# Attention scores from three rounded products, with keys split per head and a longer pipeline

### What is the reference?

```python
q = _rope(_rmsnorm(x @ Wq.T, q_norm_w), pos)        # 32 heads of 128
k = _rope(_rmsnorm(x @ Wk.T, k_norm_w), pos)        # 8 heads of 128
v = x @ Wv.T
k_all = concat([k_cache[block_table], k], axis=1)   # 512 + 32 keys
v_all = concat([v_cache[block_table], v], axis=1)
scores = einsum('bqhd,bkhd->bhqk', q, k_all) * SCALE
scores = where(valid, scores, -1e30)
probs = softmax(scores)
o = einsum('bhqk,bkhd->bqhd', probs, v_all)
x = x + o @ Wo.T
x = x + einsum('bct,bcd->bdt', x, weights[condition])
```

### What does the change do?

The scores are formed from rounded parts (`float32r`): GpSimd writes `k_hi`, the rounded keys of one head, VectorE writes `k_lo`, the remainder, ScalarE writes `q_hi` for four units at once and VectorE `q_lo`. TensorE then forms hi x hi, hi x lo and lo x hi for each half of 272 keys, six matmuls of one pass in place of two float32 matmuls. `k_hi` and `k_lo` have two slots. The transposes and value products come one unit later in TensorE's step (4 and 5 behind, from 3 and 4), the reciprocal one later (4 from 3), and `pn` on GpSimd two later (6 from 4), behind the new cast in the same step. `prob` has eight buffers and `pn` four. ScalarE's exponential moves ahead of its copies in the step.

```diff
@@ -36,6 +36,7 @@
 
 PLACES = NPP + 2
 GROUP = 4
+EVERY = 1
 TOK = B * S
 TILES = TOK // P
 BT = P // S
@@ -586,14 +587,18 @@
     s = Scope(nc)
     sb, sem = s.sb, s.sem
     with s.ctx:
-        NS = 4
+        NS, NPN = 8, 4
         k_raw, v_raw, ident, q_scale = sh.k_raw, sh.v_raw, sh.ident, sh.q_scale
         k_in, v_in = sh.k_in, sh.v_in
         v_fresh, q_raw = sh.v_fresh, sh.q_raw
+        k_hi = sb("k_hi", [P, 2, KEYS], F32R)
+        k_lo = sb("k_lo", [P, 2, KEYS], F32R)
+        q_hi = sb("q_hi", [P, 2, GROUP // EVERY, P], F32R)
+        q_lo = sb("q_lo", [P, 2, GROUP // EVERY, P], F32R)
         seq_f = sb("seq_f", [P, B])
         mask = sb("mask", [P, S + KEYS])
         prob = sb("prob", [P, NS, KEYS])
-        pn = sb("pn", [P, NS, KEYS])
+        pn = sb("pn", [P, NPN, KEYS])
         top_s = sb("top_s", [P, NS])
         nbias = sb("nbias", [P, NS])
         total = sb("total", [P, NS])
...
@@ -653,9 +663,31 @@
         FIRST = (NPG + 1) // 2
         AT = 512 - FIRST * PSIZE
 
-        def scores(i):
-
-            return SP_[i].rearrange("p a c -> p (a c)")[:, AT:AT + KEYS]
+        def scores(u):
+
+            if rounded(u):
+                return SP_[u.slot(2)][:, :, 0:HALF]
+            return SP_[u.slot(2)].rearrange("p a c -> p (a c)")[:, AT:AT + KEYS].rearrange("p (a c) -> p a c", a=2)
+
+        def halves(ap):
+
+            return ap.rearrange("p (a c) -> p a c", a=2)
+
+        def part_slot(u):
+
+            return (u.j // EVERY) % 2
+
+        def head_keys(par, h):
+
+            return k_raw[:, par, places(h), h * PSIZE:(h + 1) * PSIZE]
+
+        def split_out(buf, u):
+
+            return buf[:, part_slot(u), :].rearrange("p (n c) -> p n c", c=PSIZE)
+
+        def group_queries(par, h):
+
+            return q_raw[:, par, h * P:(h + GROUP) * P].rearrange("p (e c) -> p e c", c=P)[:, 0:GROUP:EVERY, :]
 
         block = s.ctx.enter_context(nc.Block())
 
...
@@ -698,17 +734,28 @@
             def step(u):
                 if u.within(UNITS):
                     par, h = (u.j // HK) % 2, u.j % HK
-                    if h == 0:
-                        wait(pe, k_in[par], trips(u) * (16 * PLACES))
-                        wait(pe, q_in[par], trips(u) * 16)
+                    if rounded(u):
+                        wait(pe, klo_done, splits(u, 1))
+                    if u.slot(GROUP) == 0:
+                        wait(pe, qlo_done, groups(u, 1))
                     wait(pe, max_done, u.n(-1))
-                    first, cols = places(h).start, slice(h * PSIZE, (h + 1) * PSIZE)
-                    out = scores(u.slot(2))
-                    for at, many in ((0, FIRST), (FIRST, NPG - FIRST)):
-                        mm = nc.tensor.matmul(out[:, at * PSIZE:(at + many) * PSIZE], q_raw[:, par, h * P:(h + 1) * P],
-                                              k_raw[:, par, first + at:first + at + many, cols], start=True, stop=True)
+                    if rounded(u):
+                        qh, ql = (t[:, groups_slot(u), u.slot(GROUP) // EVERY, :] for t in (q_hi, q_lo))
+                        for half in range(2):
+                            ks = slice(half * HALF, (half + 1) * HALF)
+                            kh, kl = k_hi[:, part_slot(u), ks], k_lo[:, part_slot(u), ks]
+                            out = SP_[u.slot(2)][:, half, 0:HALF]
+                            nc.tensor.matmul(out, qh, kh, start=True, stop=False)
+                            nc.tensor.matmul(out, qh, kl, start=False, stop=False)
+                            mm = nc.tensor.matmul(out, ql, kh, start=False, stop=True)
+                    else:
+                        first, cols = places(h).start, slice(h * PSIZE, (h + 1) * PSIZE)
+                        out = SP_[u.slot(2)].rearrange("p a c -> p (a c)")[:, AT:AT + KEYS]
+                        for at, many in ((0, FIRST), (FIRST, NPG - FIRST)):
+                            mm = nc.tensor.matmul(out[:, at * PSIZE:(at + many) * PSIZE], q_raw[:, par, h * P:(h + 1) * P],
+                                                  k_raw[:, par, first + at:first + at + many, cols], start=True, stop=True)
                     mm.then_inc(s_done, 1)
-                v = u.back(3)
+                v = u.back(4)
                 if v.within(UNITS):
                     wait(pe, pn_done, v.n(1))
                     if v.slot(2) == 1:
@@ -716,14 +763,14 @@
                     wait(pe, pt_evac, v.n())
                     at = v.slot(2) * S
                     for c in range(4):
-                        tr = nc.tensor.transpose(TPa[:, c * P:(c + 1) * P], pn[:, v.slot(NS), at + c * P:at + (c + 1) * P], ident[:, :])
+                        tr = nc.tensor.transpose(TPa[:, c * P:(c + 1) * P], pn[:, v.slot(NPN), at + c * P:at + (c + 1) * P], ident[:, :])
                     tr.then_inc(pt_done, 1)
                     if v.slot(2) == 1:
 
-                        at = (v.slot(NS) - 1) * KEYS + CACHED
+                        at = (v.slot(NPN) - 1) * KEYS + CACHED
                         both = pn[:, :, :].rearrange("p u c -> p (u c)")[:, at:at + 2 * S]
                         nc.tensor.transpose(TPf[0:2 * S, 0:P], both, ident[:, :]).then_inc(ft_done, 1)
-                w = u.back(4)
+                w = u.back(5)
                 if w.within(UNITS):
                     par, h = (w.j // HK) % 2, w.j % HK
                     hd = slice(h * D, (h + 1) * D)
@@ -745,11 +792,29 @@
                         nc.tensor.matmul(bank, v_fresh[:, par, h // GROUP, :], pT_fresh[:, groups_slot(w), :],
                                          start=False, stop=True, skip_group_check=True).then_inc(fpv_done, 1)
 
-            run(pe, step, 4)
+            run(pe, step, 5)
 
         @block.scalar
         def _(act):
+            def round_queries(g):
+
+                par, h = (g.j // HK) % 2, g.j % HK
+                if h == 0:
+                    wait(act, q_in[par], trips(g) * 16)
+                wait(act, s_done, g.n(-GROUP))
+                nc.scalar.copy(q_hi[:, groups_slot(g), :, :], group_queries(par, h)).then_inc(qhi_done, 1)
+
+            round_queries(Unit(0, 0))
+
             def step(u):
+                if u.within(UNITS):
+                    wait(act, bias_done, u.n(1))
+                    nc.scalar.activation(prob[:, u.slot(NS), :], prob[:, u.slot(NS), :], ACT.Exp,
+                                         bias=nbias[:, u.slot(NS):u.slot(NS) + 1], scale=q_scale[:, bass.ds(u.n(), 1)],
+                                         accum_out=total[:, u.slot(NS):u.slot(NS) + 1]).then_inc(exp_done, 1)
+                g = u.back(-GROUP)
+                if g.slot(GROUP) == 0 and g.within(UNITS):
+                    round_queries(g)
                 v = u.back(3)
                 if v.within(UNITS):
                     wait(act, pt_done, v.n(1))
@@ -764,11 +829,6 @@
                             e = v.slot(GROUP) - 1 + i
                             ev = nc.scalar.copy(pT_fresh[e * S:(e + 1) * S, groups_slot(v), e * P:(e + 1) * P], TPf[i * S:(i + 1) * S, 0:P])
                         ev.then_inc(fresh_evac, 1)
-                if u.within(UNITS):
-                    wait(act, bias_done, u.n(1))
-                    nc.scalar.activation(prob[:, u.slot(NS), :], prob[:, u.slot(NS), :], ACT.Exp,
-                                         bias=nbias[:, u.slot(NS):u.slot(NS) + 1], scale=q_scale[:, bass.ds(u.n(), 1)],
-                                         accum_out=total[:, u.slot(NS):u.slot(NS) + 1]).then_inc(exp_done, 1)
                 w = u.back(4)
                 if w.within(UNITS) and w.slot(GROUP) == GROUP - 1:
                     par, h = (w.j // HK) % 2, w.j % HK
@@ -787,14 +847,19 @@
                     else:
                         nc.scalar.copy(o_out[:, par, (GROUP - KEPT) * P:], bank).then_inc(o_evac, 1)
 
-            run(act, step, 4)
+            run(act, step, 4, straight_end=True)
 
         @block.gpsimd
         def _(pool):
             nc.gpsimd.memset(pT_fresh[:, :, :], 0.0).then_inc(fresh_zero, 1)
 
             def step(u):
-                x = u.back(GATHER_LAG)
+                if u.within(UNITS) and rounded(u):
+                    par, h = (u.j // HK) % 2, u.j % HK
+                    landed = [(k_in[par], trips(u) * (16 * PLACES))] if h == 0 else []
+                    waits(pool, pool_passed, landed + [(s_done, u.n(-2 * EVERY + 1))])
+                    nc.gpsimd.tensor_scalar(split_out(k_hi, u), head_keys(par, h), 1.0, 1.0, ALU.mult, ALU.mult).then_inc(khi_done, 1)
+                x = u.back(GATHER_LAG + 2)
                 if x.within(UNITS - HK) and x.j % HK in (0,) + GATHER_AT:
                     h, par = x.j % HK, (x.j // HK + 1) % 2
                     b = batch(x) + 1
@@ -805,15 +870,15 @@
                     else:
                         waits(pool, pool_passed, [(sh.row_set, b + 1), (pv_done, x.n(-h))])
                         gather_values(nc, sh, v_c, par, (GATHER_AT.index(h),))
-                v = u.back(4)
```

(41 more changed lines are left out.)

### Where does the old version spend its time?

One profiled execution on the slowest core, in us unless ns is written; L12 is line 12 of the kernel. 1 busy time (PEld: TensorE's weight loads), 2 busy tenths in 40 slices (PEclk: granted clock), 3 DMA queues, 4 the chain that ended last, 5 costly groups with the idle time before them and its releaser, 6 DMA issues. The chain is left out here.

```text
span 1168.9 us, 25261 instructions
## 1 busy us (share of the span) xinstructions
PE 1138.0 (97%) x6608; PEld 958.7 (82%) x6608; DVE 631.3 (54%) x1635; ACT 652.7 (56%) x1433; POOL 576.2 (49%) x663
## 2 busy tenths in 40 slices
PE   7988999999979999999999999999999999999998
PEld 5866788888858888888888888888888887888885
DVE  6299998888853343434444444344443444554555
ACT  4344555555557777777777777777777774000000
POOL 0178899889945555545555555545555551000000
PEclk9999999999989999999999999999999999999999
DMA  6555333442268888787879788887879763463421
GB/s 236 203 175 171 109 118 117 148 130 82 90 201 282 267 285 278 266 279 261 289 249 305 251 282 269 272 280 264 283 261 299 247 221 100 135 188 113 135 80 72
DMA packets 202167, 242.36 MB, mean 207 GB/s; under 512 B 18835, under 2 KB 166803, under 8 KB 200724
## 3 DMA queue, kind: packets, MB, share of 16 engines
q1 hardware_dynamic: 182162, 174.70, 46.9%
q0 software_dynamic: 18432, 67.12, 16.8%
q10 hardware_dynamic: 1538, 0.13, 0.1%
HBM read 202.04 MB, written 39.85 MB: 207 GB/s over the span
## 5 line engine op out<-in xcount | busy, mean ns | idle before, releaser
L861 DVE CUSTOM_DVE_ANT_0 prob<-scores,mask 128x544 f32<-128x544 f32 x256 | 185.5, 725 | 362.1 <-PE scores L708 356.6
L813 POOL TENSOR_SCALAR pn<-prob,rtotal 128x544 f32<-128x544 f32 x256 | 190.9, 746 | 232.1 <-DVE rtotal L869 201.1
L708 PE MATMUL scores<-k_raw,q_raw 128*128 128x288 f32 (+1 forms) x1024 | 279.9, 397 | 4.7 <-DVE top_s L861 2.6
L738 PE MATMUL outT<-pT,v_raw 128*128 128x128 f32 x2048 | 270.3, 275 | 0.0
L738 PEld LDWEIGHTS outT<-pT,v_raw 128*128 128x128 f32 x2048 | 248.8, 192 | 0.0
L769 ACT ACTIVATE prob<-prob,nbias,q_scale 128x544 f32<-128x544 f32 x256 | 215.3, 841 | 48.3 <-DVE nbias L873 44.4
L708 PEld LDWEIGHTS scores<-k_raw,q_raw 128*128 128x128 f32 x1024 | 181.8, 193 | 63.0 <-issue 32.1
L757 ACT COPY pT<-probsT 128x512 f32<-128x512 f32 x256 | 150.2, 587 | 113.8 <-PE probsT L719 103.4
L177 POOL DMA_INDIRECT v_raw<-in_v_c,row_now x128 | 140.3, 1096 | 38.4 <-issue 25.5
L477 POOL TENSOR_TENSOR o_raw<-o_raw,v_raw 128x256 f32<-128x256 f32 x160 | 142.3, 909 | 27.4 <-ACT o_raw L436 26.9
L719 PE MATMUL probsT<-ident,pn 128*128 128x128 f32 x1024 | 153.9, 273 | 0.0
(11 more groups left out here) (98 smaller groups left out, 1412.6 us busy)
## 6 DMA issues: line engine op xcount, KB each, us to landing
k_raw<-in_kT SPq DMA_DIRECT2D x512, 128.0 KB
kq_fresh<-o_raw SPq DMA_DIRECT2D x80, 256.0 KB, 2.3
q_raw<-kq_fresh SPq DMA_DIRECT2D x32, 512.0 KB, 4.5
heads_out<-o_out SPq DMA_DIRECT2D x32, 384.0 KB
o_raw<-heads_out SPq DMA_DIRECT2D x6, 2048.0 KB, 9.5
wo_raw<-in_w_all SPq DMA_DIRECT2D x11, 1024.0 KB, 5.5
k_raw<-kq_fresh SPq DMA_DIRECT2D x64, 128.0 KB
wo_raw<-in_woT SPq DMA_DIRECT2D x8, 1024.0 KB, 11.6
```

Source lines behind the costliest of these rows:

```text
L708: mm = nc.tensor.matmul(out[:, at * PSIZE:(at + many) * PSIZE], q_raw[:, par, h * P:(h + 1) * P], k_raw[:, par, first + at:first + at + ma ...
L738: mm = nc.tensor.matmul(out, v_raw[:, par, c, hd], pT[:, w.slot(2), c * P:(c + 1) * P], start=(c == 0 and w.slot(GROUP) == 0), stop=False, ...
L813: nc.gpsimd.tensor_scalar(pn[:, v.slot(NS), :], prob[:, v.slot(NS), :], rtotal[:, v.slot(NS):v.slot(NS) + 1], 1.0, ALU.mult, ALU.mult).the ...
L861: nc.vector.tensor_tensor_reduce(prob[:, p4, :], scores(v.slot(2)), mask[:, places(h).start * S:places(h).start * S + KEYS], 1.0, -3e38, A ...
```

### How fast was the old version?

| | before |
|---|---|
| time, median of 3 | 1170.93 us (1170.89 to 1171.14) |
| profiled execution | 1171.02 us, span 1168.9 us |
| TensorE matmul busy | 1138.0 us (97%) |
| VectorE busy | 631.3 us (54%) |
| ScalarE busy | 652.7 us (56%) |
| GpSimd busy | 576.2 us (49%) |
| mean granted TensorE clock | 0.996 of full speed |

### What was predicted before the run?

TensorE bounds the attention before; after, it takes turns with GpSimd: 2.6 us idling (handover 0.39, cast and `pn` 0.75 each, gather 0.55, handoffs 0.2) less 0.2 saved, times 256, adds 620 to 1171 us: 1790 us, range 1660 to 1950.

### Faster or slower?

Change in run time: +96.1%.

| | before | after |
|---|---|---|
| time, median | 1171.03 us | 2296.26 us (2293.55 to 2299.6) |
| ratio | | 1.961 (95% interval 1.9576 to 1.9644) |
| span of the profiled execution | 1168.9 us | 2295.2 us |
| TensorE matmul busy | 1138.0 us (97%) | 1537.0 us (67%) |
| GpSimd busy | 576.2 us (49%) | 862.5 us (38%) |

From the page of the kernel after: busy tenths and granted clock in 40 slices, and then the groups that answer to those of before (busy us, mean ns, idle before and its releaser).

What follows compares the result with a forecast made beforehand.

Steps and rivals of the forecast that it cites:

- a chain between TensorE and GpSimd: Attention: cast waits for scores of u-2, `pn` of u-6 stands behind it; 2.6 us of TensorE idling in a unit.
- The rival: From the experiment moving `pn` first: added casts and remainders, and GpSimd slowed by VectorE, keep time above 1900 us; no chance given.
- the clock: A TensorE idle half of the time might be granted less clock, adding to the time; no size given.
- The sum: Per attention unit: 2.6 us idling less 0.2 us saved, 2.4 us times 256, 620 us on top of 1171 us.
- `pn` and the gather in the chain: GpSimd's part of the idling: `pn` 0.75 us per unit, gather 1.10 us in half of the units, counted as 0.55 us.
- the 0.75 us of the sum: GpSimd's cast of 544 columns in each unit, taken to last as long as `pn`, 0.75 us.
- The saving on the scores: TensorE's scores in fewer passes: about 0.2 us less in each of 256 units, 50 us alone.
- the forecast's 0.7 us for the scores: Scores shorten from 0.92 us to about 0.7 us: 1632 columns in one pass each where 544 took four.

### Why it was slower, and why by more than forecast

**The main cause, forecast rightly: a chain between TensorE and GpSimd.** The prediction said that GpSimd's cast of unit u waits for the scores of unit u-2, that `pn` of unit u-6 stands behind it in GpSimd's program, and that this very `pn` is what TensorE needs next after the scores of u-2. In the profile after, TensorE's transposes wait 722.5 us for `pn`; in 400 to 900 us of the kernel before TensorE was busy all the time. Moving `pn` (with the gather) ahead of the cast in GpSimd's step, and nothing else, took the time from 2296 to 1279 us: 1017 of the 1125 us lost hang on that order. The rival, that the added casts and remainders are simply too much work, is out for that part: they are all still there at 1279 us. Bringing `pn` one unit nearer with the cast still first gave 1354 us, so it is the distance between the two programs that matters, and not which instruction stands first.

**The step that failed: the clock.** The sum, 1790 us with a range of 1660 to 1950 us, took TensorE's own work in a unit at the full clock; that idling could lower the clock was said, but no term was made for it and the range had little room. Measured: granted clock 0.68 in the attention, and TensorE busy 4.1 us in a unit where the sum had 2.3 us (2.51 us before, less 0.2). With zeros multiplied in the idle time, the chain unchanged, the clock was 0.994 and the time 1925 us. So the clock is 371 us, a third of the loss, and without it the time would have been inside the range. The Trainium skill, TensorE: Matmul & The Clock Gate, in "HAM oscillation — how this bites in real kernels", tells of a kernel whose bursts of products between DMA waits all start at the lower clock. The trace agrees in part: one burst had 0.57 and the next 0.51, with the full clock in three idle microseconds between them, but over 400 to 2000 us only 126 of 227 bursts began at the lower level. The waits here are for another engine and not for a DMA.

**Two terms that were too small: `pn` and the gather in the chain.** The forecast took them from the profile before, 0.75 and 1.10 us. In the kernel with the zeros, at the full clock, they took 1.05 and 1.50 us on average. That adds 0.30 us, and 0.40 us in half of the units: 0.50 x 256 = 128 us, which brings 1790 to 1918 us beside the 1925 us measured. That it comes so near is partly luck: the cast took 0.64 us and not the 0.75 us of the sum (28 us less), and the scores saved 0.13 us less than forecast (33 us more), and these two nearly cancel. Both grow only beside VectorE's new `k_lo`, whose two inputs are both in SBUF: `pn` took 1.28 us when it started with it and 0.74 us when `k_lo` was cut to 32 keys; the gather took 1.10 us when it was issued after `pn` and 1.11 us with the short `k_lo`. For `pn` this is what the Trainium skill states (SBUF — State Buffer, "Who interferes with whom"): a VectorE instruction with two SBUF inputs contends with a GpSimd instruction that reads SBUF. The same section of the Trainium skill infers that such an instruction leaves the issue of a gather alone; the runs show 0.4 us more for it, and the measurement decides.

**The saving on the scores stayed small.** The forecast gave the three products in one pass 0.2 us less in a unit than two float32 products. With `pn` first and only 32 keys split, TensorE was busy 2.44 us in a unit (534.5 us in 219), against 2.51 us before: 0.07 us, or 18 us in all. Starts, which are not modelled, show where the forecast's 0.7 us for the scores went. In the kernel with the zeros:

```profile
1007.39 0.37 PE L753 MATMUL scores<-k_hi,q_hi 128*128 128x272 f32 x1
...
1007.60 0.29 PE L754 MATMUL scores<-k_lo,q_hi 128*128 128x272 f32 x1
...
1007.72 0.29 PE L755 MATMUL scores<-k_hi,q_lo 128*128 128x272 f32 x1
...
1008.10 0.29 PE L755 MATMUL scores<-k_hi,q_lo 128*128 128x272 f32 x1
...
1008.23 2.32 PE L767 MATMUL probsT<-fill,ident 128*128 128x256 f32 x10
```

The second product starts 0.21 us behind the first and the others 0.125 us apart, so the next work begins 0.84 us after the scores did, against 0.92 us before (599.60 to 600.52); that is the median of this kernel's units. In one unit of four the first distance was longer and the whole took about 1.15 us. Why the second product comes later than the others stays open.

**The 107 us left without the chain.** With `pn` first the kernel is still 107 us behind the one before. Cutting the remainder to 32 keys gave back 37 us, and cutting the cast too 12 us more. With both cut TensorE still waited for `pn` 55 times in 219 units, 1.15 us each and 0.29 us in a unit, which less the 0.07 us saved is about the 57 us that remain (0.22 x 256). So even with the chain gone GpSimd, with cast, gather and `pn` in one program, is late in a quarter of the units. All but one of these waits fall on two of every eight units, and in both GpSimd issues a gather just ahead of the `pn` that TensorE waits for (gather 699.74 to 700.84, `pn` 700.90 to 701.63, transposes at 701.86 after 1.15 us of waiting). Two more units of the eight have such a gather and do not wait. So the gather's place ahead of `pn` is a likely cause of this rest, but not a shown one: the gather behind `pn`, with both ahead of the cast, was not run, nor another engine for the cast, and the longer pipeline and ScalarE's new order were not put back.

The loss adds up: 107 us that are there without the chain, 646 us for the chain at the full clock, 371 us for the clock, 1124 of 1125 us.

### What carries over to other kernels?

When an in-order engine gets a new instruction that waits for a consumer to free a slot, look at what stands behind it in that engine's program, and ask whether the consumer needs that next; if so the two engines take turns, however many buffers there are elsewhere. Distances between the stages of two engines' programs have to be checked against the new wait and not only against the buffers. And idling on TensorE has to be priced twice, once as the wait and once as what the lower clock makes of the work between the waits; filling the gaps with useless products, few enough to be done before the awaited result, tells the two apart.

### What did the runs show of the hardware?

- The granted clock swung between both levels inside 15 us and was badly timed: 0.57 in a busy stretch of 4 us, 1.00 in the 3 idle ones after it, 0.51 in the 5 mostly busy ones after those, 0.50 in the wait that followed. Over 1600 us it was 0.59 while TensorE worked and 0.80 while it waited. With the waits filled by products of zeros it was 1.00, under the same waits in the program.
- With the gather issued behind `pn`, every wait of TensorE in 600 us was 2.15 to 2.37 us long, once in a unit of 5.7 us; the granted clock there was 0.79.
- Useless products that fit into the idle time made the kernel 371 us faster (2296 to 1925 us).
- A GpSimd scaling of 544 columns took 1.28 us beside a VectorE subtraction with two SBUF inputs and 0.74 us without it, while the subtraction kept its 0.73 us there; in the kernel with `pn` first in GpSimd's step the subtraction's mean was 0.85 us, and that of the scaling 0.84 us. The issue of an indirect DMA on GpSimd took 1.50 us beside the same subtraction and 1.10 us without it.
